# The low half of x2hat formed between the second and third tile of x1's statistics

### What does this kernel compute?

```python
def gnn(nf, adj, W, b):
    d = power(sum(adj, -1), -0.5)                  # 0 where the degree is 0
    return relu((adj * d[:, :, None] * d[:, None, :]) @ (nf @ W.T + b))

def ffn(x, W1, b1, Wg, bg, Wd, bd):                # 16384 tokens, 128 -> 512 -> 128, 8 experts
    H = gelu(x @ W1 + b1)
    probs = softmax(H @ Wg + bg)
    e = argmax(probs)
    return probs[e] * (H @ Wd[e] + bd[e])

x = x + gnn(layernorm(x), adj)                     # x1
x = x + ffn(layernorm(x))                          # layernorm(x1) is x2hat
```

### What does the change do?

The call of `low2(two)` is moved. Before, it stood behind the four statistics of x1 and the reduction to `index`; it now stands behind the second of the four. No instruction is added or removed, and the waits of each are as they were.

```diff
                 x1_tile(1)
+                if two:
+                    low2(two)
                 x1_tile(2)
                 last = x1_tile(3)
                 if last:
                     last.then_inc(moment_step, 1)
                 if four:
                     dve.wait_ge(place_step, 2 * four.n + 2)
                     with nc.allow_low_precision("whole numbers below 2^24, seven of eight are zero"):
                         dve.tensor_reduce(index[:, four.n % UR], place_own[:], AX_X, ALU.add).then_inc(row_ok, 1)
-                if two:
-                    low2(two)
                 if far:
```

### What does the profiler show before the change?

How to read it: one execution, slowest core, us unless ns; L and a number is a source line. 1 busy time by engine, 2 the same in 40 slices (tenths; PEclk the granted TensorE clock), 3 DMA queues, 4 the chain that set the end, 5 groups by cost and what they waited for, 6 DMA issues and landing times.

```text
span 517.8 us, 14553 instructions
## 1 busy us (share of the span) xinstructions
PE 475.3 (92%) x3329; PEld 393.0 (76%) x3330; DVE 418.9 (81%) x1958; ACT 345.1 (67%) x724; POOL 366.9 (71%) x408
## 2 busy tenths in 40 slices
PE   1599999999999999999999999999999999999970
PEld 1577766776776776776668999999999999999960
DVE  5879999999999999998768887777777777777650
ACT  2468988888988888888776555555555555555520
POOL 3425787887888888887677777777776656665761
PEclk9979999999999999999999999999999999999995
DMA  9338342333234234201344333333333222222110
GB/s 225 92 91 249 104 121 88 99 115 112 72 109 118 67 112 121 70 29 36 72 110 101 100 88 97 97 97 96 105 108 91 84 73 79 77 81 61 42 37 0
DMA packets 68983, 48.21 MB, mean 93 GB/s; under 512 B 9011, under 2 KB 64567, under 8 KB 68928
## 3 DMA queue, kind: packets, MB, share of 16 engines
q1 hardware_dynamic: 58976, 29.73, 22.9%
q0 software_dynamic: 8448, 17.52, 9.9%
q10 hardware_dynamic: 1504, 0.35, 0.3%
HBM read 29.42 MB, written 18.66 MB: 93 GB/s over the span
## 4 chain that ended last, share of the span: by engine, by line
PE 70%; DVE 14%; issue 8%; ACT 5%; DMA 1%; POOL 1%; ACTq 0%; DVEq 0%; SPq 0%
PE ps_h L632 6%; PE ps_h L633 6%; PE ps_h L634 6%; PE ps_f L646 6%; PE ps_g L646 6%; PE ps_u L646 6%; PE ps_a L646 6%; PE ps_u L537 5%; PE ps_h L556 5%; ACT agg L743 4%; PE ps_h L557 3%; PE ps_h L558 3%; PE ps_x L621 3%; DVE bn L946 3%; PE ps_a L514 2%
## 5 line engine op out<-in xcount | busy, mean ns | idle before, releaser
L485 POOL DMA_INDIRECT out_dram<-result,token x136 | 135.6, 997 | 39.4 <-issue 32.9
L457 POOL DMA_INDIRECT table<-rows,index x128 | 131.6, 1028 | 34.9 <-issue 34.5
L800 ACT ACTIVATE hidden_q<-ps_h,b_col 128x512 f32<-128x512 f32 x136 | 93.2, 686 | 87.1 <-PE ps_h L634 87.0
L757 ACT ACTIVATE hidden<-ps_h,b_col 128x512 f32<-128x512 f32 x128 | 85.3, 698 | 9.9 <-PE ps_h L558 7.5
L556 PE MATMUL ps_h<-x2hat_hi,w_hi 128*128 128x512 f32 x128 | 59.6, 465 | 8.9 <-DVE x2hat_lo L891 5.8
L632 PE MATMUL ps_h<-yhat_hi,w_hi 128*128 128x512 f32 x136 | 64.5, 474 | 0.4 <-ACT hidden_q L800 0.3
L436 POOL TENSOR_TENSOR pow_out<-pow_in,minus_half 128x8 f32<-128x8 f32 x32 | 53.2, 1663 | 9.9 <-DVE pow_in L1007 9.9
L441 POOL TENSOR_TENSOR rows<-pow_in,minus_half 128x4 f32<-128x4 f32 x32 | 33.3, 1042 | 33.3 <-DVE pow_in L1007 33.3
L556 PEld LDWEIGHTS ps_h<-x2hat_hi,w_hi 128*128 128x128 f32 x128 | 24.6, 192 | 38.8 <-issue 35.5
L633 PE MATMUL ps_h<-yhat_lo,w_hi 128*128 128x512 f32 x136 | 53.5, 393 | 0.0
L634 PE MATMUL ps_h<-yhat_hi,w_lo 128*128 128x512 f32 x136 | 53.5, 393 | 0.0
(11 more groups left out here) (143 smaller groups left out, 1164.2 us busy)
## 6 DMA issues: line engine op xcount, KB each, us to landing
rows_b<-table SPq DMA_DIRECT2D x136, 69.5 KB
x_in<-in_x_dram SPq DMA_DIRECT2D x32, 256.0 KB, 3.1
adj_in<-in_adj_dram SPq DMA_DIRECT2D x32, 256.0 KB, 3.5
out_dram<-result,token POOLq DMA_INDIRECT x136, 2.3
wd_sb<-in_L_ffn_Wd_dram SPq DMA_DIRECT2D x4, 512.0 KB, 8.0
table<-rows,index POOLq DMA_INDIRECT x128, 2.7
table<-filler SPq DMA_DIRECT2D x9, 69.5 KB
bd_all<-in_L_ffn_bd_dram SPq DMA_DIRECT2D x1, 512.0 KB, 6.6
```

The lines of the kernel that those rows point to most:

```text
L457: pool.indirect_dma_start(table, bass.IndirectOffsetOnAxis(ap=index[:, n % UR, t:t + 1], axis=0), rows[:, n % UR, t], None).then_inc(scatt ...
L485: pool.indirect_dma_start(out_rows, bass.IndirectOffsetOnAxis(ap=token[:, q.slot, t:t + 1], axis=0), result[:, q.slot, t], None, bounds_ch ...
L757: act.activation(hidden[:, c], ps_h[c % 2][:], ACT.Gelu, bias=b1_col[:, c:c + 1]).then_inc(h_sb, 1)
L800: act.activation(hidden_q[:, q.slot2, c], ps_h[c % 2][:], ACT.Gelu, bias=b1_col[:, c:c + 1]).then_inc(bh_sb, 1)
```

### What were the times without the change?

| | |
|---|---|
| median of three runs | 519.57 us (517.46 to 519.77) |
| the profiled execution's own time | 519.57 us |
| its span | 517.8 us, TensorE clock 0.98 granted |
| TensorE matmuls busy | 475.3 us, 92% |
| VectorE busy | 418.9 us, 81% |
| ScalarE busy | 345.1 us, 67% |
| GpSimd busy | 366.9 us, 71% |
| chain that ended last, by engine | PE 70%, DVE 14%, issue 8%, ACT 5% |

### What was expected?

The prediction took a ring between nearly full TensorE and VectorE to bound the first phase. At most 5.8 us of TensorE's wait, less 1.9 us, gave about 4 us saved and 515.6 us, range 512.8 to 519.2 us.

### Faster or slower?

Run time went down by 0.87%.

The changed kernel takes 514.26 us (median of six runs, 513.51 to 514.95), the kernel before 519.14 us (six runs, 517.24 to 519.95). The ratio is 0.9913, with a 95% interval of 0.989 to 0.9935: 4.9 us faster, outside the scatter of the runs. The forecast was 515.6 us, with a range of 512.8 to 519.2 us.

The account below looks back on a forecast made before the run.

Parts of the forecast that it names:

- a ring through TensorE, `agg` and VectorE's work up to the low half: First phase: VectorE waits for `agg` (8.3 us), TensorE for the low half (5.8 us); VectorE's work between is paid each iteration.
- The low half can start some 0.4 us earlier, VectorE hardly stalling: On VectorE, the low half starts near 165.5 in place of 165.91, as ScalarE's high half ends at 165.45.
- At most TensorE's wait comes out, 5.8 us: At TensorE's first hidden matmul, idle averages 0.32 us; behind that its own earlier work limits, so at most 5.8 us gained.
- About a third goes back: VectorE nearly fills, so x2hat and the chosen expert hold TensorE's transposes in some iterations: 1.9 of 5.8 us lost.
- Index and moments come later, but their consumers have room: On VectorE, index and moments come under 0.7 us later within the iteration, without holding up what uses them.
- The sum, 515.6 us: Whole kernel: 5.8 - 1.9, about 4 us saved, giving 515.6 us.
- The other side, 523.5 us by stalls for the high half: VectorE stalls 0.25 us for the high half in 32 iterations: 8 us more, less about 4; slower by over 0.5%: 0.07.

### Why was the prediction right, and which step missed?

The main cause, stated outright: in the first phase TensorE's first hidden matmul waited for the low half of x2hat, and everything that VectorE did between `agg` and the low half lengthened each iteration. The change takes two statistics and the index from there. That wait, 5.8 us in 18 iterations between 40 and 215 us, went to nothing, and an iteration became 7.45 us in place of 7.63 us (from the third to the 24th start of the same instruction). This is shown, not only argued: with VectorE's order as before and TensorE reading the low half last in its first chunk, an iteration took 7.43 us and the kernel 513.79 us.

- **What bounds the first phase: a ring through TensorE, `agg` and VectorE's work up to the low half, in which VectorE's work is paid once an iteration.** Right. With the low half moved ahead of the index alone, 0.08 us of VectorE's time, the iteration became 0.08 us shorter and the kernel took 516.86 us. Summing the degrees over half their columns, which takes 0.27 us of VectorE's work away off the ring, left the iteration at 7.63 us.
- **The low half can start some 0.4 us earlier, VectorE hardly stalling.** Right. In the iteration of 160 to 165 us after the change, the high half ended at 161.05 and the low half started at 161.19 with no wait; over the whole span VectorE waited for the high half twice, 0.5 us in all. One statistic further forward the stall is there: 2.3 us over the span, and the kernel took 515.34 us.
- **At most TensorE's wait comes out, 5.8 us, not the 0.4 us an iteration.** Right as a bound on the whole, as 3.84 us came out over the 21 iterations, and wrong in what sets it. With the low half behind the third statistic, some 0.28 us earlier, the kernel took 513.62 us, as good as with 0.4 to 0.5 us. What stops the gain is the next wait in line, which is told under the next item.
- **About a third goes back, because VectorE fills up and x2hat and `chosen` hold TensorE.** This step missed: the cause was wrong, and that the size came out near was luck, as two errors cancelled. One iteration of TensorE, from the gate matmuls (L568) over the first hidden chunk to the second (both L556), before and then after:

```profile
165.40 1.06 PE L568 MATMUL ps_g<-hidden,wg_sb 128*32 128x512 f32 x8
...
166.83 0.49 PE L556 MATMUL ps_h<-x2hat_hi,w_hi 128*128 128x512 f32 x1 [0.37 <-DVE x2hat_lo L891]
...
167.64 0.60 PE L575 MATMUL ps_r<-ident,logits_t 128*128 128x128 f32 x4
...
167.99 0.48 PE L556 MATMUL ps_h<-x2hat_hi,w_hi 128*128 128x512 f32 x1
```

```profile
161.23 1.06 PE L568 MATMUL ps_g<-hidden,wg_sb 128*32 128x512 f32 x8
...
162.18 0.17 DVE L980 TENSOR_REDUCE index<-place_own 128x4 int32<-128x32 f32 x1
...
162.22 0.51 PE L556 MATMUL ps_h<-x2hat_hi,w_hi 128*128 128x512 f32 x1
...
162.36 0.69 ACT L762 ACTIVATE logits_t<-ps_g,bg_col 128x512 f32<-128x512 f32 x1 [0.44 <-PE ps_g L568]
...
163.10 0.42 PEld L575 LDWEIGHTS ps_r<-ident,logits_t 128*128 128x128 f32 x4 [0.34 <-ACT logits_t L762]
163.10 0.66 PE L575 MATMUL ps_r<-ident,logits_t 128*128 128x128 f32 x4
...
163.51 0.48 PE L556 MATMUL ps_h<-x2hat_hi,w_hi 128*128 128x512 f32 x1
```

ScalarE's copy of the logits starts behind the gate matmuls and is ready at 162.36 + 0.69 = 163.05 us. TensorE, which no longer loses time in front of its first chunk, now comes to the logits before that, and its weight loads waited 7.0 us for them in all. The means of the starts over the 21 iterations give the price. From the gate to the first chunk TensorE took 1.37 us before and 1.00 us after, so 0.37 us came out of each iteration, more than the idle time recorded there. From the first to the second chunk it took 1.15 us and 1.31 us, so 0.16 us went back. All other stretches together grew by 0.02 us, which is all that x2hat and `chosen` can have cost: cutting 0.27 us of VectorE's work an iteration from the changed kernel brought just that 0.02 us. So the 3.84 us are 7.7 - 3.4 - 0.4 us, and not 5.8 us less a third. The wait for `chosen` did grow (0.3 to 2.8 us), and it is what costs when the low half goes further forward (6.1 us).

That the logits are the limit also shows in the kernel where the low half stood behind the third statistic:

```profile
160.25 1.06 PE L568 MATMUL ps_g<-hidden,wg_sb 128*32 128x512 f32 x8
...
161.32 0.49 PE L556 MATMUL ps_h<-x2hat_hi,w_hi 128*128 128x512 f32 x1
...
162.53 0.48 PE L556 MATMUL ps_h<-x2hat_hi,w_hi 128*128 128x512 f32 x1
```

The first chunk comes 0.08 us later behind the gate than after the change (161.32 - 160.25 = 1.07 us against 162.22 - 161.23 = 0.99 us), and the second at the same distance, 2.28 us. On average the way from the gate to the second chunk is 2.31 to 2.32 us in all the kernels in which TensorE no longer waits for the low half, and 2.52 us before. No run made the logits come earlier, so what an iteration would take without that wait is not shown.

- **Index and moments come later, but their consumers have room.** Right. GpSimd's wait for the moments was 14.6 us between 40 and 215 us, against 14.8 us before. TensorE's transposes of the logits wait for the index too, which was done at 162.18 + 0.17 = 162.35 us, ahead of the logits at 163.05. With the index where it was before and TensorE reading the low half last, the wait for the logits was the same 7.0 us.
- **The sum, 515.6 us.** 1.3 us too high: the kernel before took 519.14 us in six runs in place of the 519.57 us of three, and the gain was 4.9 us in place of 4.0 us. The sum counted 40 to 215 us and little more. In the profiled executions the third low half also came 1.95 us earlier, and about 0.5 us was given back over the last eight groups. The 1.95 us can't be put down to the change: the kernel before with only its degrees cut shows 1.89 us of the same (third low half at 41.90 against 43.79 us). TensorE's clock differed there. These are 30 to 32 us, before and then after (the clock is the third number from the end):

```profile
30.00:32.00 2.00, 2.00 (x10) 1.80 (x9) 1.37 (x6) 1.62 (x4) 1.16 (x1) 0.50 0.00 0
```

```profile
30.00:32.00 2.00, 2.00 (x16) 1.75 (x15) 1.77 (x8) 1.66 (x4) 1.56 (x1) 0.93 0.00 0
```

From 28 to 30 us the granted clock was 0.50 in both traces, which is the level of 1.2 GHz, with TensorE busy throughout. It then rose to 1.00, the level of 2.4 GHz, within 30 to 32 us after the change, and within 32 to 34 us before. In the eight kernels traced, the third low half starts between 41.01 us (mean clock of 28 to 34 us 0.98) and 43.79 us (0.56, the kernel before). How much of the start belongs to the change and how much to when the clock rose stays open.

- **The other side, 523.5 us by stalls for the high half.** The mechanism is real but small: even one statistic further forward it stalled 10 of 32 times, and that kernel was still 3.1 us faster than the one before.

### What carries over to other kernels?

When two nearly full engines wait for each other once an iteration, the time of an iteration is the length of that ring, and work is cheap anywhere but on it. Move the instruction that the other engine waits for forward until its consumer no longer waits or its own input isn't ready, whichever comes first, and expect the smaller of the distance moved and the consumer's idle time, less what the next wait in line takes back (here 0.37 us an iteration, less 0.16 us for the logits and 0.02 us elsewhere); or let the consumer use the late operand last, which gave the same here for an edit of a few lines. To see it, compare the starts of one instruction over many iterations: that showed 0.02 us an iteration, where TensorE's busy share only went from 96% to nearly 100%.

### What did the runs show of the hardware that was not expected?

- TensorE's recorded busy time took in waiting. After the change it reads 159.74 of 160 us while its weight loads waited 7.0 us for `logits_t` in nearly the same window (40 to 215 us); the four transposes of the logits, 0.60 us as a group where their weights were loaded ahead, read 0.66 us where they weren't. Idle time was recorded too small as well: 5.8 us in front of the first chunk before the change, where the start of that chunk came 21 x 0.37 = 7.7 us nearer in all.
- VectorE's operations overlap at their ends. The low half lasts 0.67 us, and the next operation starts 0.59 us behind it (161.19 to 161.78); a statistic lasts 0.29 us and holds the next up by 0.20 us. What an operation costs a ring is this pitch, and not its duration: the index lasts 0.17 us and cost the iteration 0.08 us.
